# Attention and experts on one core: column sums turned at four places of a unit, last value batch moved to chunk 2

**Trace summary.** How to read it: one execution, slowest core, us unless ns; L and a number is a source line. 1 busy time by engine, 2 the same in 40 slices (tenths; PEclk the granted TensorE clock), 3 DMA queues, 4 the chain that set the end, 5 groups by cost and what they waited for, 6 DMA issues and landing times. The chain is left out here.

```text
span 3107.4 us, 99055 instructions
## 1 busy us (share of the span) xinstructions
PE 2964.5 (95%) x27826; PEld 1262.1 (41%) x27826; DVE 2504.2 (81%) x2663; ACT 2436.4 (78%) x4786; POOL 428.1 (14%) x1275
## 2 busy tenths in 40 slices
PE   6989999999999999999999999999999999989998
PEld 3423333333333333333333333333333333378887
DVE  5699999999999999999999999999999999321111
ACT  5268898898988998888898898988888898822221
POOL 0001111111111111111111100011111111013231
PEclk9889999999999999999999999999999999999999
DMA  6212222222222222222221111111112122135553
GB/s 195 74 30 46 46 46 46 46 46 46 45 45 41 43 43 46 46 46 46 46 46 46 45 45 41 43 43 46 46 46 46 46 46 46 70 114 212 210 205 128
DMA packets 90445, 204.62 MB, mean 66 GB/s; under 512 B 30881, under 2 KB 68007, under 8 KB 72231
## 3 DMA queue, kind: packets, MB, share of 16 engines
q1 hardware_dynamic: 83498, 187.89, 24.7%
q0 software_dynamic: 6912, 16.28, 1.5%
HBM read 182.59 MB, written 22.85 MB: 66 GB/s over the span
## 5 line engine op out<-in xcount | busy, mean ns | idle before, releaser
L828 DVE TENSOR_REDUCE chunk_max<-ring 128x1 f32<-128x1024 f32 x2048 | 2364.8, 1214 | 172.4 <-PE ring L480 166.1
L700 ACT ACTIVATE big<-st 128x512 f32<-128x512 f32 x4096 | 2190.6, 596 | 159.3 <-PE st L471 101.3
L512 PE MATMUL pv<-big,v_unit 128*32 128x256 f32 x16384 | 1310.1, 391 | 66.4 <-POOL v_unit L961 46.2
L480 PE MATMUL ring<-keys,queries 48*128 48x512 f16 x4096 | 1256.6, 385 | 13.7 <-DVE chunk_max L828 11.3
L471 PE MATMUL st<-queries,keys 51*128 51x512 f16 x4096 | 1256.7, 382 | 10.6 <-issue 8.5
L471 PEld LDWEIGHTS st<-queries,keys 51*128 51x128 f16 x4096 | 340.7, 93 | 890.3 <-issue 794.6
L512 PEld LDWEIGHTS pv<-big,v_unit 128*32 128x32 f32 x16384 | 326.5, 108 | 705.8 <-issue 692.1
L480 PEld LDWEIGHTS ring<-keys,queries 48*128 48x128 f16 x4096 | 352.2, 93 | 54.8 <-DVE chunk_max L828 42.9
L990 POOL TENSOR_TENSOR wide<-o_sum,inv_sum 128x64 f32 (+1 forms) x128 | 37.5, 293 | 1710.6 <-DVE inv_sum L835 1698.5
L727 ACT ACTIVATE big<-ring,b_sb 128x256 f32<-128x256 f32 x184 | 77.0, 470 | 241.4 <-PE ring L603 241.4
L603 PE MATMUL ring<-big,v_all 128*128 128x256 f32 x736 | 164.7, 382 | 0.8 <-DVE big L919 0.8
(11 more groups left out here) (107 smaller groups left out, 906.2 us busy)
## 6 DMA issues: line engine op xcount, KB each, us to landing
keys<-k_parts SPq DMA_DIRECT2D x256, 256.0 KB
v_all<-w SPq DMA_DIRECT2D x46, 1024.0 KB, 7.1
keys<-k_parts SPq DMA_DIRECT2D x256, 128.0 KB
queries<-q_parts SPq DMA_DIRECT2D x256, 32.0 KB
queries<-max_rows SPq DMA_DIRECT2D x384, 1.0 KB
x_sb<-x SPq DMA_DIRECT2D x4, 1024.0 KB, 9.7
token_rows<-wide SPq DMA_DIRECT2D x4, 1024.0 KB, 4.6
q_parts<-wide SPq DMA_DIRECT2D x32, 128.0 KB
```

The source lines that it names most:

```text
L480: ins = nc.tensor.matmul(ring[:, c % 2, half, :], queries[0:SPLIT_ROWS, t, qt * P:(qt + 1) * P], keys[0:SPLIT_ROWS, t, kc * KCHUNK + half ...
L512: last = nc.tensor.matmul(pv[c:c + VCOL, lo:hi], v_unit[:, t, j, :], probs[:, j % PBUFS, lo:hi], start=(j < 4 and half == 0), stop=(j >= K ...
L700: nc.scalar.activation(probs[:, j % PBUFS, :], st[:, (1 + item) % STBUFS, :], ACT.Exp, scale=0.25).then_inc(st_taken, 1)
L828: nc.vector.tensor_reduce(chunk_max[:, t, c // NKC, c % NKC:c % NKC + 1], ring[:, c % 2, :, :].rearrange("p a b -> p (a b)"), axis=X_AXIS, ...
```

**Old kernel.**

- median of three runs: 3111.61 us
- profiled execution: 3109.28 us, span 3107.4 us
- TensorE matmul busy: 2964.5 us (95%)
- VectorE busy: 2504.2 us (81%)
- ScalarE busy: 2436.4 us (78%)
- GpSimd busy: 428.1 us (14%)
- TensorE granted clock, 300 to 2500 us: 1.00 of full speed

**Computes.**

```python
xn = layernorm(x)                                   # x: 1 x 4096 x 256
qkv = (xn @ Wqkv + bqkv).reshape(b, s, H, 3 * HD)   # H = 16, HD = 16
scores = einsum('bqhd,bkhd->bhqk', q, k) / sqrt(16)
attn = softmax(scores, axis=-1)
out = einsum('bhqk,bkhd->bqhd', attn, v).reshape(b, s, e) @ Wout + bout
expert_id = argmax(einsum('bsh,he->bse', xn, wr) + br)
y = gelu(xn @ w1[expert_id] + b1) @ w2[expert_id] + b2
result = x + out + y
```

**Modification.** The stacked identity goes. pv_sb is turned as it is, 128 columns at a time, by four transposes in four st buffers before tiles 10, 12, 14 and 16; the maxima are turned in the last of these. ScalarE copies 17 of each 32 columns of each to a new tile, o_cols, and GpSimd adds the four groups in two steps. The unit's last value batch, of which a half each stood behind tiles 5 and 7 of the next unit, stands whole behind tile 5, and ScalarE's copy of pv behind exponential 5 where it stood behind 7.

```diff
-ITEMS = KT + 1
-AUX_ITEM = KT // 2
+AUX_AT = (10, 12, 14, 16)
+ITEMS = KT + len(AUX_AT)
+LAST_AT = 5
...
+def exp_item(step, j):
+    return j + sum(j >= at for at in turned_at(step))
...
-            def aux(s, maxima, sums):
-
-                slot = 0 if isinstance(s, int) and s == -1 else (1 + AUX_ITEM) % STBUFS
-                score_slot(aux_item(s))
+            def turned(s, j, maxima, sums):
+
+                k = turned_at(s).index(j)
+                item = j + k
+                slot = (1 + item) % STBUFS
+                score_slot(item_base(s) + item)
+                if k == len(turned_at(s)) - 1 and maxima:
+                    last = turn_maxima(s, slot)
                 if sums:
-                    pe_wait(pv_copied, s)
-                    for qt in range(QT):
-                        last = nc.tensor.matmul(st[:, slot, qt * VCOL:(qt + 1) * VCOL], pv_sb[:, qt * P:(qt + 1) * P],
-                                                stack[:, :], start=True, stop=True)
-                if maxima:
-                    pe_wait(parts_ready, s + 2)
-                    last = nc.tensor.transpose(st[:, slot, O_COLS:O_COLS + P // 2].bitcast(F16)[0:SHIFTS * QT, 0:P],
-                                               max_parts[:, :], identh[:, :])
+                    if k == 0:
+                        pe_wait(pv_copied, s)
+                    last = nc.tensor.transpose(st[:, slot, 0:P], pv_sb[:, k * P:(k + 1) * P], ident[:, :])
                 last.then_inc(st_full, 1)
...
-                        if b < 0 and prev:
+                        if b < 0 and prev and j < LAST_AT:
                             pv_batch(s - 1, 1 - t, NBATCH + b, half)
+                        if j == LAST_AT and prev:
+                            pv_batch(s - 1, 1 - t, NBATCH - 1, 0)
+                            pv_batch(s - 1, 1 - t, NBATCH - 1, 1)
...
-                    if j == BATCH + PV_AT + 2 and prev:
+                    if j == LAST_AT and prev:
                         copy_pv(s)
...
 # ScalarE, turned(): for each of the four
+                    last = nc.scalar.activation(o_cols[:, k, :, :],
+                                                st[:, slot, 0:P].rearrange("p (g v) -> p g v", g=GROUPS)[:, :, 0:D + 1], ACT.Copy)
...
 # VectorE, invert()
-                wait(dve, st_taken, aux_item(s) + 1)
+                wait(dve, o_ready, s)
                 nc.vector.reciprocal(inv_sum[:, :], o_sum[:, :, D]).then_inc(inv_ready, 1)
...
 # GpSimd, scale()
+                nc.gpsimd.tensor_tensor(o_pairs[:, :, :, :], o_cols[:, :, 0:2, :], o_cols[:, :, 2:4, :], ALU.add).then_inc(pairs_summed, 1)
+                wait_alone(pool, pairs_summed, s, pool_turns)
+                nc.gpsimd.tensor_tensor(o_sum[:, :, :], o_pairs[:, :, 0, :], o_pairs[:, :, 1, :], ALU.add).then_inc(o_ready, 1)
                 wait_alone(pool, inv_ready, s, pool_turns)
```

More of the change, by code:

```diff
@@ L44 @@
 VCOL = 32
-O_COLS = QT * VCOL
+O_COLS = 2 * P
+GROUPS = P // VCOL
 DMA = 16
@@ L72, in item_base, with turned_at, last_turned @@
 def item_base(step):
-    return 1 + ITEMS * step
-def aux_item(step):
-    return 0 if isinstance(step, int) and step == -1 else item_base(step) + AUX_ITEM
+    return 1 if isinstance(step, int) and step == 0 else ITEMS * step - 2
+def turned_at(step):
+    return AUX_AT[-1:] if isinstance(step, int) and step == 0 else AUX_AT
+def exp_item(step, j):
+    return j + sum(j >= at for at in turned_at(step))
+def last_turned(step):
+    if isinstance(step, int) and step == -1:
+        return 0
+    return item_base(step) + AUX_AT[-1] + len(turned_at(step)) - 1
 def build(nc, x, w_qk, w_vr, b_qk, b_vr, w_out, b_out, w1, b1, w2, b2,
-          c_ident, c_identh, c_before, c_ones, c_heads, c_stack, c_shift, c_route, c_tokens, out):
+          c_ident, c_identh, c_before, c_ones, c_heads, c_shift, c_route, c_tokens, out):
     ctx = ExitStack()
@@ L155, in build @@
         max_rows = sb("max_rows", [SHIFTS * QT, 2, P], F16)
+        o_cols = sb("o_cols", [P, QT, GROUPS, D + 1])
+        o_pairs = sb("o_pairs", [P, QT, 2, D + 1])
         o_sum = sb("o_sum", [P, QT, D + 1])
@@ L166, in build @@
         heads = sb("heads", [P, P])
-        stack = sb("stack", [P, VCOL])
         col_sums = sb("col_sums", [P, 4])
@@ L237, in build @@
         inv_ready = sem("inv_ready")
+        pairs_summed = sem("pairs_summed")
+        o_ready = sem("o_ready")
         out_scaled = sem("out_scaled")
@@ L270, in build @@
         SUM_STORES = ((0, CH), (CH, 2 * CH), (2 * CH, 3 * CH), (3 * CH, TILES - 2), (TILES - 2, TILES))
-        W_LOADS = 15
+        W_LOADS = 14
         W_BLOCK = 4 * DMA
@@ L285, in _ @@
             sp.dma_start(heads[:, :], c_heads).then_inc(w_loaded, 16)
-            sp.dma_start(stack[:, :], c_stack).then_inc(w_loaded, 16)
             sp.dma_start(wvr_sb[:, :, :], w_vr.rearrange("(k p) n -> p k n", p=P)).then_inc(w_loaded, 16)
@@ L354, in step @@
                         load_unit(s + 1, 1 - t, LOW, b_loaded[1 - t])
-                    wait_alone(sp, st_taken, aux_item(s) + 1, sp_turns)
+                    wait_alone(sp, st_taken, last_turned(s) + 1, sp_turns)
                     for n in range(SHIFTS):
@@ L468, in exp_scores @@
             def exp_scores(s, t, j):
-                item = j + (1 if j >= AUX_ITEM else 0)
+                item = exp_item(s, j)
                 score_slot(item_base(s) + item)
@@ L484, in max_scores, with turn_maxima @@
                     ins.then_inc(ring_full, 1)
-            def aux(s, maxima, sums):
-                slot = 0 if isinstance(s, int) and s == -1 else (1 + AUX_ITEM) % STBUFS
-                score_slot(aux_item(s))
-                if sums:
-                    pe_wait(pv_copied, s)
-                    for qt in range(QT):
-                        last = nc.tensor.matmul(st[:, slot, qt * VCOL:(qt + 1) * VCOL], pv_sb[:, qt * P:(qt + 1) * P],
-                                                stack[:, :], start=True, stop=True)
-                if maxima:
-                    pe_wait(parts_ready, s + 2)
-                    last = nc.tensor.transpose(st[:, slot, O_COLS:O_COLS + P // 2].bitcast(F16)[0:SHIFTS * QT, 0:P],
-                                               max_parts[:, :], identh[:, :])
+            def turn_maxima(s, slot):
+                pe_wait(parts_ready, s + 2)
+                return nc.tensor.transpose(st[:, slot, O_COLS:O_COLS + P // 2].bitcast(F16)[0:SHIFTS * QT, 0:P],
+                                           max_parts[:, :], identh[:, :])
+            def turned(s, j, maxima, sums):
[5 more added lines that the diff above has]
+                    last = turn_maxima(s, slot)
+                if sums:
+                    if k == 0:
+                        pe_wait(pv_copied, s)
+                    last = nc.tensor.transpose(st[:, slot, 0:P], pv_sb[:, k * P:(k + 1) * P], ident[:, :])
                 last.then_inc(st_full, 1)
@@ L503, in pv_batch @@
                 if half == 0:
-                    pe_wait(st_taken, item_base(s) + BATCH * (b + 1) + (1 if BATCH * b >= AUX_ITEM else 0))
+                    pe_wait(st_taken, item_base(s) + exp_item(s, BATCH * b + BATCH - 1) + 1)
                     if b == 0:
@@ L524, in step @@
                 for j in range(KT):
-                    if j == AUX_ITEM and (aux_max or aux_sum):
-                        aux(s, aux_max, aux_sum)
+                    if exp and j in turned_at(s):
+                        turned(s, j, aux_max, aux_sum)
+                    if not exp and aux_max and j == AUX_AT[-1]:
+                        turn_maxima(s, 0).then_inc(st_full, 1)
                     if exp:
@@ L559, in _ @@
             for qt in range(QT):
-                last = nc.tensor.matmul(st[:, 1, qt * VCOL:(qt + 1) * VCOL], pv_sb[:, qt * P:(qt + 1) * P],
-                                        stack[:, :], start=True, stop=True)
+                last = nc.tensor.transpose(st[:, 1, qt * P:(qt + 1) * P], pv_sb[:, qt * P:(qt + 1) * P], ident[:, :])
             last.then_inc(st_full, 1)
@@ L673, in copy_pv, with copy_maxima, turned @@
                 if not (isinstance(s, int) and s < 2):
-                    wait(act, st_full, item_base(s - 1) + AUX_ITEM + 1)
+                    wait(act, st_full, last_turned(s - 1) + 1)
                 nc.scalar.activation(pv_sb[:, :], pv[:, :], ACT.Copy).then_inc(pv_copied, 1)
-            def aux(s, t, n, slot, maxima, sums):
-                wait(act, st_full, n + 1)
-                if sums:
[L682 to L689, removed]
+            def copy_maxima(s, t, slot):
+                if not (isinstance(s, int) and s < 1):
+                    wait(act, b_loaded[1 - t], B_LOADS * ((s + 1) >> 1))
+                return nc.scalar.activation(max_rows[:, 1 - t, :], st[:, slot, O_COLS:O_COLS + P // 2].bitcast(F16)[0:SHIFTS * QT, 0:P],
+                                            ACT.Copy)
+            def turned(s, t, j, maxima, sums):
+                k = turned_at(s).index(j)
```

(33 more changed lines are left out.)

**After the run.** Run time went up by 0.88%.

The change took 3136.24 us (median of 4 runs, 3135.15 to 3140.6) against 3110.99 us (4 runs, 3109.18 to 3116.57): 1.0088 times the kernel before, 95% interval 1.0075 to 1.0101. It is slower by 25 us; 115 us less had been forecast.

The account below looks back on a forecast made before the run. VectorE's waits of 1.36 us a unit were taken to bound the gain at about 170 us. TensorE's savings of 0.45 and about 0.4 us came to about 0.9 us times 127, some 115 us: 2996 us, range 2960 to 3050.

Parts of the forecast that it names:

- both savings counted on for TensorE: Attention loop, each unit: TensorE's own work was to fall by 0.45 us and its wait by about 0.4 us.
- The price of a turn: Mid-unit: one more turn costs about 0.11 us; four, with the turn of the maxima, about 0.7 us, against 1.15 us extra.
- some exposed start: Mid-unit turns: an allowance without its own figure, inside the 0.7 us for four turns and the turn of the maxima.
- The wait at chunk 4: TensorE's 0.41 us wait for the copy of the finished sums should go, the copy ending well before.
- VectorE as the limit: Attention loop: VectorE's waits, 1.36 us a unit, bound the gain at about 170 us and should fall to about 0.4 us.
- VectorE's one chunk in hand: Mid-unit: VectorE's queue of one chunk can largely absorb the turns, about 0.7 us in four places.
- The strongest way to slower: At the turns: four buffer waits of 0.4 us outweigh the savings by about 0.75 us a unit, near 3205 us; slower 0.05.
- The sum: Whole attention loop: about 0.9 us a unit times 127, some 115 us, giving 2996 us.
- the 0.1 given back: Short waits, with three score buffers also holding four turns and behind the double batch, cost perhaps 0.1 us.
- GpSimd's additions: Two additions on GpSimd lie off the path, before the inverse that is taken some six chunks later.
- ScalarE's three extra copies: ScalarE, each unit: at most 3 x 0.23 = 0.7 us beside 32 exponentials of 0.534 us; it has room.

**Why the prediction was wrong.**

The change made the kernel 25 us slower (3136.24 against 3110.99 us), where 115 us less had been forecast. The main cause: both savings counted on for TensorE, which paces the loop, came to nothing. In a unit of 19.84 us the four chunks around the turns went from 5.59 to 5.68 us, because a turn that stands alone between other matmuls costs 0.26 us and not the 0.11 counted, and the stretch around the moved value batch from 2.87 to 2.92, because TensorE then waits for ScalarE elsewhere. That it is a loss and not a balance is ScalarE's part: with half of each exponential left out, the change (3098.16 us) is level with the kernel before (3099.24 us); with half of VectorE's maxima left out it stays 21 us slower.

- **The price of a turn.** Four turns and the turn of the maxima were put at 0.7 us of TensorE time, against 1.15 us for what they replace. Measured, the four chunks with them run 1.25 us over plain ones (5.68 - 4 x 1.107), against 1.16 before: 1.05 for four lone turns, 0.03 for the maxima, and 0.17 of waiting in two of the chunks. The 0.11 us for a turn was read from pairs of equal transposes, as the second one's share. It is right for a turn behind its like: with each turn issued twice, a chunk that holds no waiting took 1.48 instead of 1.37 us, and four together took 0.56 us. A turn alone between a value batch and a score takes 0.26 us, because the passage costs 0.15 us once in each place, and the change went from one place to four. The forecast's "some exposed start" was this term: beside 4 x 0.11 us it left at most 0.26 us for all starts and the maxima, and four passages alone take 0.6. The Trainium skill, page "TensorEngine Tiling (Array Packing)", section "Key Properties", states that a change of tiling mode drains TensorE. The kinds here do differ in tiling, and the 0.15 us agree with that. Number format alone is not the reason: behind the same fp32 value batch an fp32 turn of 128 columns begins after 0.57 us, the fp16 turn of the maxima of 12 columns after 0.45, its weights being loaded while the batch still runs (at 1508.09 us with the maxima turned first, the batch running to 1508.49). Whether its tiling or the small size of its weights allows that, no run here shows.
- **The wait at chunk 4.** TensorE's wait before a unit's first value batch, for ScalarE's copy of the finished sums, was to go, as the copy would end well before that batch. It did go (0.41 us in the unit read, 0.52 us on average), and waits for ScalarE came in its place: 0.47 + 0.15 us in one unit, 25.8 us over 60 units, 0.43 a unit. With the whole batch behind tile 5, the scores of tiles 6 to 9 have no value work between them; TensorE makes them in 0.22 us each while ScalarE needs about 0.53 for an exponential, and the copy as well, with three buffers between the two. With the moved batch alone the kernel took 6 us more than the kernel before; with ScalarE's copy two exponentials later the change took 73 us more than as it is, 24 of them in the last two units at a granted clock of 0.50. What the double batch saves in itself (16 matmuls in 1.00 us where two batches with their passages take 2 x 0.57) is eaten too.
- **VectorE as the limit.** The forecast read its waits, 1.36 us a unit, as what there was to gain, and wanted them down to 0.4. They fell to 72.1 us in 60.1 units, 1.20 us, while VectorE's busy time rose from 18.47 to 18.80 us a unit: it now waits 297 times where it waited 121, and each time the overlap with the reduction before is lost (1.21 us alone, about 1.13 from start to start in a run). That VectorE's one chunk in hand would absorb the turns did not matter, as TensorE's own time set the unit. Halving VectorE's work gave the kernel before 27 us, not the 170 that the waits were read as.
- **The strongest way to slower.** It was that each turn holds a score buffer until ScalarE catches up, four waits of 0.4 us, to end near 3205 us. It had ScalarE and the three buffers right and the place wrong: not mainly the turns (1.44 us falls to 1.37 for one of four when ScalarE is faster) but the moved batch (2.92 falls to 2.71 us).
- **The sum.** By its own terms it was generous: 0.45 + 0.41 us, less the 0.1 given back, is 0.76 us a unit and not 0.9, some 97 us.
- **What held.** GpSimd's additions (426 and 309 ns) lie off the path, and ScalarE's three extra copies (228 ns each) fit.

With the four turns alone, the value batch as before, the kernel took 20.7 us more. A unit in mid-attention is 0.12 us longer, which makes 16; in the profiled executions, 21 us apart, another 2 us lie in the attention's first units and 3 outside the attention.

Versions that beat both kernels came from the corrected account: the stack matmuls kept, with the maxima turned ahead of them (3097.78 us, ratio 0.9956, 0.9939 to 0.9972), and the four turns in one buffer with the maxima at tile 20 (3096.2 us, 0.9959, 0.9946 to 0.9972).

**What to carry to other kernels.**

Price a matmul by the place it will stand in: read a row where it has the same neighbours, and count a change of kind (here 0.15 us) for every place in which it is put; spreading a group over four places pays that four times. Before moving work out of a stretch, ask what it kept apart: value batches between scores were what let ScalarE keep up with three buffers. And find the engine that paces a loop by halving one engine's work at a time; the waits of an engine that follows are not a sum to be won.

**What the runs showed of the hardware that was not expected.**

- TensorE: a group's cost depends on its order. The turn of the maxima began 0.45 us behind a value batch where a score or an fp32 turn begins after 0.57; put first, it made the same nine matmuls 0.12 us shorter.
- Two value batches in a run take 1.00 us, one takes 0.57: 0.14 us of a lone batch is the passage to the scores.
- A loop body of six units instead of two made TensorE stand still for up to 4.0 us in an iteration, with 300 packets (4.92 MB) on the queue that loads instructions in place of 20 (0.33 MB). The Trainium skill, page "Runtime: NRT & Kernel Launch", section "Instruction fetch mechanics", states that a taken branch whose target is not in the window held forces a fetch of it before execution goes on; the trace agrees, with these numbers. With the loop back at two units the packets were 20 again, and the kernel took 3102.64 us in place of 3177.92.
- Even the loop of two units has a seam: the stretch between the value batches on either side of it is 1.59 us, against 1.13 between the two units inside.
